# A layer norm's scaling, turning and copying in two halves and two banks, a later clearing of the query buffer, and a division by halves

### Which function is being tuned?

```python
def _layernorm(x, axis=-1, eps=1e-05):
    m = jnp.mean(x, axis=axis, keepdims=True)
    v = jnp.var(x, axis=axis, keepdims=True)
    return (x - m) / jnp.sqrt(v + eps)
...
x = x + _L0_xattn_ref(_layernorm(x), mask, ctx_2048, ctx_2048, ...)   # over 12,544 context rows
x = x + _L0_attn_ref(_layernorm(x), ...)
x = x + _L0_ffn_ref(_layernorm(x), ...)
x = x + _L1_xattn_ref(_layernorm(x), ctx_2048, mask)                  # over the context
x = x + _L1_attn_ref(_layernorm(x), ..., gamma, beta)                 # a second layer norm inside
x = x + _L1_ffn_ref(_layernorm(x), ...)
x = x + _L2_xattn_ref(_layernorm(x), ctx_2048, mask, ...)             # over the context
x = x + _L2_attn_ref(_layernorm(x), ...)                              # 16 heads of 32
x = x + _L2_ffn_ref(_layernorm(x), ...)
x = x + _L3_xattn_ref(_layernorm(x), ctx_2048, ...)                   # over the context, 32 heads of 16
x = x + _L3_attn_ref(_layernorm(x), ...)
x = x + _L3_ffn_ref(_layernorm(x), ...)                               # two RMS norms inside
```

### Which lines change?

`norm` scales its last step in two halves of 256 columns, each with its own semaphore step; TensorE turns two blocks of the first half into bank 7 and two of the second into bank 6; ScalarE copies the two halves with two instructions. Where there is a gain, the step that is halved is the multiplication by the gain, and where there is a shift, its addition. The argument `turn_later` would let a caller place the turning itself; no call gives it, nor `second`. In `l1_xattn` a small product moves from bank 6 to bank 5. In `l2_attn` the clearing waits for the norm's copy where it waited for `x`. The division at the end of `l3_xattn` takes two banks at a time for the reciprocal and for the addition to `x`, and still one bank at a time for the multiplication.

```diff
 def norm(core, ready, src, dst, dstT, eps, rms=False, gain=None, shift=None, operands=None, scale=1.0,
-         square=None):
+         square=None, turn_later=None, second=6):
...
+    halves = [slice(h * D // 2, (h + 1) * D // 2) for h in range(2)]
+    banks = [ps[7], ps[second]]
...
-        if rms:
-            steps = [lambda: nc.vector.tensor_scalar(dst, src, rstd[:, 0:1], None, ALU.mult)]
-        else:
-            steps = [lambda: nc.vector.tensor_scalar(dst, src, moments[:, 0:1], rstd[:, 0:1], ALU.subtract, ALU.mult)]
+
+        def scaled(at):
+            if rms:
+                return nc.vector.tensor_scalar(dst[:, at], src[:, at], rstd[:, 0:1], None, ALU.mult)
+            return nc.vector.tensor_scalar(dst[:, at], src[:, at], moments[:, 0:1], rstd[:, 0:1], ALU.subtract, ALU.mult)
+
         if gain is not None:
-            steps.append(lambda: nc.vector.tensor_tensor(dst, dst, gain, ALU.mult))
-        if shift is not None:
-            steps.append(lambda: nc.vector.tensor_tensor(dst, dst, shift, ALU.add))
-        for n, step in enumerate(steps[:-1]):
-            link(step())
-            if n == 0:
-                after(dve, operands)
-        steps[-1]().then_inc(*c.up("normed"))
+            link(scaled(slice(0, D)))
+            after(dve, operands)
+            if shift is not None:
+                link(nc.vector.tensor_tensor(dst, dst, gain, ALU.mult))
+        for at in halves:
+            if shift is not None:
+                last = nc.vector.tensor_tensor(dst[:, at], dst[:, at], shift[:, at], ALU.add)
+            elif gain is not None:
+                last = nc.vector.tensor_tensor(dst[:, at], dst[:, at], gain[:, at], ALU.mult)
+            else:
+                last = scaled(at)
+            last.then_inc(*c.up("normed"))
+        dve.wait_ge(*c.at("normed", 2))
...
     if dstT is None:
-        return c.at("normed", 1)
-
-    @c.on(nc.tensor)
-    def _(pe):
-        pe.wait_ge(*c.at("normed", 1))
-        for i in range(DC):
-            last = nc.tensor.transpose(ps[7][:, i * P:(i + 1) * P], dst[:, i * P:(i + 1) * P], core.ident)
-        last.then_inc(*c.up("normed_turned"))
+        return c.at("normed", 2)
+
+    normed = [c.at("normed", h + 1) for h in range(2)]
+
+    def turn_normed(pe):
+        for h in range(2):
+            pe.wait_ge(*normed[h])
+            for i in (2 * h, 2 * h + 1):
+                last = nc.tensor.transpose(banks[h][:, i * P:(i + 1) * P], dst[:, i * P:(i + 1) * P], core.ident)
+            last.then_inc(*c.up("normed_turned"))
+
+    if turn_later is None:
+        turn_normed(nc.tensor)
+    else:
+        turn_later.append(turn_normed)

     @c.on(nc.scalar)
     def _(act):
-        act.wait_ge(*c.at("normed_turned", 1))
-        nc.scalar.activation(dstT.rearrange("p c t -> p (c t)"), ps[7][:, :], ACT.Copy, scale=scale).then_inc(
-            *c.up("norm_copied"))
-
-    return c.at("norm_copied", 1)
+        for h in range(2):
+            act.wait_ge(*c.at("normed_turned", h + 1))
+            nc.scalar.activation(dstT[:, 2 * h:2 * h + 2, :].rearrange("p c t -> p (c t)"), banks[h][:, halves[h]],
+                                 ACT.Copy, scale=scale).then_inc(*c.up("norm_copied"))
+
+    return c.at("norm_copied", 2)
...
-                V.tensor_scalar(any_seen[:, :], ps[6][:, 0:1], 1.0, None, ALU.min).then_inc(*c.up("chosen_made"))
+                V.tensor_scalar(any_seen[:, :], ps[5][:, 0:1], 1.0, None, ALU.min).then_inc(*c.up("chosen_made"))
...
-                nc.tensor.matmul(ps[6][:, 0:1], core.ones, any_seen[:, :], start=True, stop=True).then_inc(
+                nc.tensor.matmul(ps[5][:, 0:1], core.ones, any_seen[:, :], start=True, stop=True).then_inc(
...
         @c.on(nc.gpsimd)
         def _(pool):
-            after(pool, core.x_ready)
+            after(pool, turned)
             nc.gpsimd.memset(own_qT[:, :, :].rearrange("p h t -> p (h t)"), 0.0).then_inc(*c.up("zeroed"))
...
-            for t in range(4):
-                dve.wait_ge(*c.at("bank_turned", t + 1))
-                rows = ps[t][:, 0:2 * P].rearrange("p (e j d) -> p e j d", e=2, j=4)
-                own = inverse[:, 2 * t:2 * t + 2, :]
-                at = slice(t * P, (t + 1) * P)
+            for t in range(2):
+                dve.wait_ge(*c.at("bank_turned", 2 * t + 2))
+                rows = core.banks[:, 2 * t:2 * t + 2, 0:2 * P].rearrange("p t (n d) -> p t n d", d=32)
+                own = inverse[:, 4 * t:4 * t + 4, :].rearrange("p (t e) j -> p t (e j)", t=2)
+                at = slice(t * 2 * P, (t + 1) * 2 * P)
                 link(V.reciprocal(own, rows[:, :, :, W16]))
-                link(V.tensor_tensor(out[:, at].rearrange("p (j e d) -> p e j d", j=4, e=2),
-                                     rows[:, :, :, 0:W16], own.unsqueeze(3).to_broadcast([P, 2, 4, W16]), ALU.mult))
+                for n in (2 * t, 2 * t + 1):
+                    link(V.tensor_tensor(out[:, n * P:(n + 1) * P].rearrange("p (j e d) -> p e j d", j=4, e=2),
+                                         ps[n][:, 0:2 * P].rearrange("p (e j d) -> p e j d", e=2, j=4)[:, :, :, 0:W16],
+                                         inverse[:, 2 * n:2 * n + 2, :].unsqueeze(3).to_broadcast([P, 2, 4, W16]),
+                                         ALU.mult))
                 last = V.tensor_tensor(core.x[:, at], core.x[:, at], out[:, at], ALU.add)
             last.then_inc(*c.up("x_ready"))
```

### What does the profiler show before the change?

One profiled execution on the slowest core, in us unless ns is written; L12 is line 12 of the kernel. 1 busy time (PEld: TensorE's weight loads), 2 busy tenths in 40 slices (PEclk: granted clock), 3 DMA queues, 4 the chain that ended last, 5 costly groups with the idle time before them and its releaser, 6 DMA issues.

```text
span 3167.8 us, 57611 instructions
## 1 busy us (share of the span) xinstructions
PE 3020.5 (95%) x20185; PEld 2428.2 (77%) x20185; DVE 2151.6 (68%) x3536; ACT 1750.5 (55%) x3133; POOL 936.8 (30%) x378
## 2 busy tenths in 40 slices
PE   7999999998899999999689999999997799999988
PEld 6888888887588888888468888888884388888744
DVE  5677677673488888888568888888883355555251
ACT  4445455442344444444157777777772199999422
POOL 4778787780133333343111111111110000000000
PEclk9999999999899999999899999999998899999999
DMA  7555555555666666665564444444432677778653
GB/s 278 179 198 194 182 205 183 186 179 182 223 193 189 189 201 184 187 200 170 158 179 116 111 114 98 115 111 110 105 79 106 203 182 187 188 188 187 203 186 136
DMA packets 471321, 535.53 MB, mean 169 GB/s; under 512 B 227552, under 2 KB 329952, under 8 KB 458272
## 3 DMA queue, kind: packets, MB, share of 16 engines
q1 hardware_dynamic: 471200, 533.99, 56.5%
HBM read 377.88 MB, written 156.01 MB: 169 GB/s over the span
## 4 chain that ended last, share of the span: by engine, by line
PE 93%; DVE 3%; ACT 2%; DMA 1%; issue 1%; POOL 0%; SPq 0%; DVEq 0%; ACTq 0%
PE banks L92 20%; PE banks L94 20%; PE banks L93 20%; PE banks L2187 7%; PE banks L2201 6%; PE banks L1576 6%; PE banks L341 2%; PE banks L378 2%; PE banks L420 2%; PE banks L591 1%; PE banks L2485 1%; PE banks L1598 1%; PE banks L862 1%; PE banks L1801 1%; ACT scores L517 0%
## 5 line engine op out<-in xcount | busy, mean ns | idle before, releaser
L894 POOL TENSOR_TENSOR rnorm<-sumsq,minus_half 128x32 f32<-128x32 f32 (+1 forms) x196 | 670.0, 3429 | 178.9 <-DVE sumsq L951 168.6
L92 PE MATMUL banks<-w,col_parts 128*128 128x512 f32 x1568 | 612.7, 391 | 0.0
L94 PE MATMUL banks<-w,col_parts 128*128 128x512 f32 x1568 | 610.7, 390 | 0.0
L93 PE MATMUL banks<-w,col_parts 128*128 128x512 f32 x1568 | 610.4, 389 | 0.0
L2258 ACT ACTIVATE probs<-banks 128x1024 f32<-128x1024 f32 x392 | 400.3, 1026 | 22.8 <-PE banks L2187 3.0
L2237 DVE CAST keysT<-turned 64x2048 fp32r<-64x2048 f32 x196 | 239.3, 1221 | 176.6 <-PE banks L2201 173.5
L94 PEld LDWEIGHTS banks<-w,col_parts 128*128 128x128 f32 x1568 | 294.3, 188 | 61.6
L93 PEld LDWEIGHTS banks<-w,col_parts 128*128 128x128 f32 x1568 | 294.4, 188 | 59.9
L92 PEld LDWEIGHTS banks<-w,col_parts 128*128 128x128 f32 x1568 | 294.4, 188 | 59.9
L1631 DVE CUSTOM_DVE_ANT_0 probs<-banks,mask 128x896 f32<-128x896 f32 x224 | 244.1, 1090 | 120.5 <-PE banks L94 111.6
L1694 POOL TENSOR_TENSOR value_parts<-values,value_parts 128x896 fp32r<-128x896 f32 x56 | 118.6, 2118 | 652.6 <-ACT value_parts L1725 652.6
(11 more groups left out here) (403 smaller groups left out, 5558.5 us busy)
## 6 DMA issues: line engine op xcount, KB each, us to landing
weight_ring<-in_weights SPq DMA_DIRECT2D x98, 1024.0 KB, 4.8
rows<-in_ctx_rows SPq DMA_DIRECT2D x196, 256.0 KB, 3.2
narrow_keys<-turned SPq DMA_DIRECT2D x98, 512.0 KB, 2.9
grouped_keys<-turned SPq DMA_DIRECT2D x392, 128.0 KB, 2.1
keysT<-grouped_keys SPq DMA_DIRECT2D x56, 896.0 KB, 6.5
turned<-narrow_keys SPq DMA_DIRECT2D x196, 256.0 KB, 4.0
raw_cols<-in_ctxT_chunks SPq DMA_DIRECT2D x194, 256.0 KB, 3.3
narrow_values<-values SPq DMA_DIRECT2D x98, 272.0 KB, 2.1
```

Of the source, the lines that this page charges most:

```text
L92: nc.tensor.matmul(out, short(sh), short(mh), start=start, stop=False)
L93: nc.tensor.matmul(out, short(sh), short(ml), start=False, stop=False)
L94: return nc.tensor.matmul(out, short(sl), short(mh), start=False, stop=stop)
L894: nc.gpsimd.tensor_tensor(rnorm[p][:, :], sumsq[p][:, :], core.minus_half[:, 0:heads], ALU.pow).then_inc(c.sem("rnorm_ready"), 1)
```

### How fast was the old version?

| | before |
|---|---|
| time, median of 3 runs | 3171.96 us (3170.34 to 3173.38) |
| the profiled execution's own time | 3169.11 us |
| span of its profile | 3167.8 us |
| PE busy | 3020.5 us (95% of the span) |
| DVE busy | 2151.6 us (68%) |
| ACT busy | 1750.5 us (55%) |
| POOL busy | 936.8 us (30%) |
| chain of waits that ended last, by engine | PE 93%, DVE 3%, ACT 2%, DMA 1%, issue 1% |

### Did it help?

Run time stayed within half a per cent, down by 0.24%.

| | before | changed |
|---|---|---|
| time, median of 9 runs each, side by side | 3170.34 us (3166.44 to 3173.38) | 3162.50 us (3160.07 to 3166.17) |
| ratio | | 0.9976 (95% interval 0.9966 to 0.9986) |
| span of the profile | 3167.8 us | 3160.5 us |
| PE busy | 3020.5 us | 3020.6 us |

The change takes 7.8 us off, with an interval of 4.4 to 10.8 us. Timed a second time, in 11 runs beside 21 of the kernel before, it took off 5.45 us by the medians (3169.24 to 3163.79), at a ratio of 0.9981 (0.9972 to 0.9990).

A forecast was written before the change was run, and what follows sets the result against it. TensorE was taken as the bound (PE 93% of the chain of waits), with gains only in gaps between small layers. Norms 3.9, l2_attn's clearing 1.45 and division 0.45 sum to 5.8 us less: 3166.2 us, range 3163.2 to 3169.6.

The forecast's parts named there:

- L2 attention's term: In l2_attn the scaling takes 2.00 us beside the clearing, 0.55 elsewhere; clearing moved behind the copy, so 1.45 us go.
- 0.35 us for each of 11 norms: Gaps between small layers: halves save 0.4 us per norm, taken as 0.35; 11 of 13 turned norms on the path, 3.9 us.
- The forecast's reasons: In each norm: first scaled half ready some 0.2 us earlier, last copy about 0.4 us where 0.60 stood.
- The division: End of l3_xattn: two reciprocals and two additions less save some 0.7 us, second bank's wait costs about 0.25: 0.45 us.
- The strongest way to the other side: Two extra handovers of each half outweigh the overlap, 0.6 us in 11 norms: about 3178.5 us; slower by over 0.2%: 0.05.

### Why was the prediction wrong: the direction held, L2 attention's term was too small and the start too high?

The time was forecast 5.8 us below the 3171.96 us of the first three runs, at 3166.2 (3163.2 to 3169.6), and came out at 3162.5. The direction was right. What failed is the size of three terms (too small for L2 attention, and not what was forecast for the norms ahead of it and behind it), the start from three runs, and the width of the range. The first two put the time outside together: 7.8 us below the same start, or 5.8 below the right one, would have been inside.

**The main cause is L2 attention, and its term was mis-sized.** It is the stage in which the later clearing and the halves come together, and its gain is 2.9 us. The forecast gave this stage 1.8 us: 1.45 because the scaling no longer waits for GpSimd's clearing of the query buffer, and 0.35 for the halves. TensorE's clock behind the shorter wait was put at nothing. Measured from its norm to the next one, the stage went from 37.29 us to 34.33, and to 34.38 in a second profile: 2.9 us. The wait itself was read rightly. VectorE's scaling took 2.00 us beside a clearing of 1.81 us, and 1.14 us beside one of 0.95 us, ending 0.28 us after it both times. What was missing are 1.15 us on TensorE's clock. In the changed kernel the turnings (TensorE's four transposes of the norm's output) came before the clock fell and took 0.76 us for 1.12; the 64 projections behind them, the stage's first matrix products, took 8.90 us for 9.41, because the clock was back at its higher level 3.2 us behind their start where it was 4.2; and the eight products of the stage's output took 4.30 us for 4.58. It took both parts of the change to get this, and the two profiles of the changed kernel agree to 0.05 us in the stage. With the later clearing alone the way from the scaling to the first projection fell by 1.90 us, but the clock was back only 6.1 us behind the projections' start, they grew to 10.30 us, and the stage won 0.38. With the norm's halves alone the stage won nothing (37.30 us). Putting the clearing back in the changed kernel cost 3.2 us (3163.79 to 3167.03, medians of 11 runs each), and in the profiles 3.06 us in this stage. In all eight profiles of the kernels compared here the granted clock fell from 1.00 to 0.50 in the gap ahead of these projections and rose to 1.00 under them, 3.2 to 6.1 us behind their start; the later it rose, the longer they took (8.90 to 10.30 us). The Trainium skill says in "TensorE: Matmul & The Clock Gate", section "What's actually happening", that the slow clock (1.2 GHz) is the default state and that activity lifts it to 2.4 GHz; these two levels agree.

**0.35 us for each of 11 norms was right up to the next product and wrong as a gain.** From the scaling to the next product a norm took 2.40 us before and 2.06 after where the turnings ran on the slower clock, and 1.95 and 1.70 where they ran on the faster. The forecast's reasons were off by a little: a half takes VectorE 0.41 us where 0.55 was the whole, so the turnings begin 0.13 us earlier and not 0.2. But what the products then do with it varies. From L2's feed-forward norm to the end the forecast had five norms and the division, 2.2 us; the kernel won 0.62 us there in one profile and 0.61 in the other (716.92 to 716.30 and 716.31). In L3 attention the 32 products behind the norm took 16.54 us for 16.17, as the clock came back 5.2 us behind their start where it was 4.4, and the 64 behind the last norm 29.41 for 29.13. Two norms whose output isn't turned became 0.26 us longer each, since two halves take 0.73 us for 0.55, nothing overlaps them, and the next step follows 0.08 us later; the forecast left these out. Ahead of L2 attention's norm it had five norms, 1.75 us. There four profiles without the halves reached that norm at 2412.71 to 2413.95 us and four with them at 2409.87 to 2411.71, on the mean 2.6 us earlier. About 0.4 of this is chance: the eight output products of L1 attention take 3.67 or 5.37 us with the same code, and were fast in three of the four profiles with the halves and in two of the four without.

**The division was near.** The forecast had 0.45 us; alone, it made its stage 0.32 us shorter. Two reciprocals and two additions fewer brought 0.53 us, and the wait for the second bank took back 0.23.

**That the forecast difference came out near is luck: errors offset each other.** By the traces the parts are 2.6 us ahead of L2 attention (1.75 forecast), 2.9 in it (1.8) and 0.6 behind it (2.2), 6.1 us against 5.8. The comparison with the kernel before gave 7.8 us (4.4 to 10.8) the first time and 6.0 by its ratio of 0.9981 (3.2 to 8.9) the second. So the forecast difference lies in both intervals, while the forecast time doesn't hold. The start has 1.6 us of that: the nine runs of before have a median of 3170.34 us, 1.6 below the three that the forecast started from. And the range ended 3.0 us below the forecast where single runs of one kernel lay 7 us apart (3166.44 to 3173.38).

**The strongest way to the other side**, two more handovers that cost more than the overlap (0.6 us in each of 11 norms), did not occur: with the norm's halves alone the kernel took 3166.49 us beside 3168.83.

What stays open is why, in L2 attention, the clock is back 3.2 us behind the projections' start with both parts of the change and only 6.1 us behind it with the later clearing alone. What the rows show is that TensorE began the projections 0.2 to 0.3 us after the clock had fallen in the first case and 0.7 us after it in the second. The later clearing alone was profiled once, so it isn't shown that it always gives back so much. Where in time the clock is granted was not tried by itself.

### What carries over to other kernels?

A helper of GpSimd that nobody waits for can still hold VectorE: look for a VectorE row that takes longer than its like (2.00 us for 0.55) and for the GpSimd row that ends just ahead of its end (0.28 us here), then move that work to where VectorE does nothing that the path needs. Halving a step of a chain shortened it where the next engine could start on the first half (2.40 us to 2.06), and lengthened it by 0.26 us where none could, so halve by call and not in the helper. Gains of tenths of a microsecond ahead of TensorE are to be checked in the products behind the gap too, in more than one profile, since the clock may add to what the handover won or take it back: the later clearing was worth 3.06 us in its stage with the halves and 0.38 without.

### What did the runs show of the hardware that was not expected?

- The same eight products behind the same waits took 3.67 us in one execution and 5.37 in another; the granted clock over them was 1.00 and 0.69.
- A shorter wait left TensorE slower in one profile. Behind a wait of 3.13 us and turnings at 0.66 us, 64 projections took 10.30 us; behind one of 4.58 us and turnings at 1.12 us they took 9.41.
- VectorE's scaling of 512 columns takes 0.55 us and of 256 columns 0.41, two of them in a row 0.73: halving this step saved only a quarter of its time up to the first half.
